# A graph transformer on one core: the indices of an edge pass copied once with its gathers unrolled, the fourth layer's attention run beside two passes, attention steps further apart

## The edit

1. In `sum_edges` and `max_edges` ScalarE copies the indices of all 416 edge tiles at the start of the pass, in one instruction, in place of one copy of 4 for each batch. GpSimd's 416 gathers of a pass are written out one by one, in place of 8 or 4 unrolled batches and a loop; a gather waits only for its row buffer, of which there are as many as before.
2. Layer 3's attention is no longer run after the convolutions. Its totals half (`MixTotals`) is carried by the first pass of the second convolution, and its rows half (`MixRows`) by the second pass: a node tile for every fourth batch, so 25 tiles in 104 batches, with its steps as phases of lags 0 to 7. Its weights and tiles lie in `sums_t`, which is free at that time.
3. In `attention` (now used by layers 0 and 1) later steps come first in a slot, and the lags between steps are larger.

The diff, cut to its core:

```diff
@@ sum_edges @@
-        index = sb("index", [128, NB, K], I32)
+        index = sb("index", [128, ET_MAIN], I32)
...
         @block.gpsimd
         def _(pool):
-            def gather(q, j):
-                pool.wait_ge(indexed, q + 1)
-                pool.sem_inc(batch_begun, 1)
-                if not (isinstance(q, int) and q < NB):
+            pool.wait_ge(indexed, 1)
+            for q in range(Q):
+                if q >= NB:
                     pool.wait_ge(rows_used, q - (NB - 1))
-                    pool.sem_inc(batch_begun, 1)
-                for k in range(K):
+                for t in range(q * K, (q + 1) * K):
                     nc.gpsimd.indirect_dma_start(
-                        out=rows[:, j, k, 0:D], out_offset=None, in_=table,
-                        in_offset=bass.IndirectOffsetOnAxis(ap=index[:, j, k:k + 1].bitcast(U32), axis=0),
-                    ).then_inc(gathered[j], 16)
-
-            run_slots(pool, Q, NB, [(0, gather)])
+                        out=rows[:, q % NB, t % K, 0:D], out_offset=None, in_=table,
+                        in_offset=bass.IndirectOffsetOnAxis(ap=index[:, t:t + 1].bitcast(U32), axis=0),
+                    ).then_inc(gathered[q % NB], 16)
 
         @block.scalar
         def _(act):
-            def number(q, j):
-                if not (isinstance(q, int) and q < NB):
-                    act.wait_ge(gathered[j], (q - j) * (16 * K // NB))
-                nc.scalar.copy(index[:, j, :], records[:, bass.ds(q * K, K), 0]).then_inc(indexed, 1)
+            nc.scalar.copy(index[:], records[:, 0:ET_MAIN, 0]).then_inc(indexed, 1)
...
@@ max_edges: the same for its gathers, and @@
-            run_slots(act, Q, NB, [(0, number), (0, make_steps), (1, move_breaks), (2, move_back)])
+            run_slots(act, Q, NB, [(0, make_steps), (1, move_breaks), (2, move_back)])
...
@@ attention, totals half @@
-                run_slots(pe, NT, U, [(0, products), (2, totals)])
+                run_slots(pe, NT, U, [(3, totals), (1, products)])
-                run_slots(act, NT, U, [(0, stage)] + ([(1, exp)] if feature else []))
+                run_slots(act, NT, U, ([(2, exp)] if feature else []) + [(0, stage)])
-                run_slots(dve, NT, U, [(0, take)] + ([(1, join)] if feature else []))
+                run_slots(dve, NT, U, ([(2, join)] if feature else []) + [(1, take)])
@@ attention, rows half @@
-                run_slots(pe, NT, U, [(0, queries), (1, mix), (2, turn), (3, output)])
+                run_slots(pe, NT, U, [(5, output), (4, turn), (2, mix), (0, queries)])
-                run_slots(act, NT, U, [(0, split), (2, move)])
+                run_slots(act, NT, U, [(4, move)] + ([(1, exp)] if feature else []) + [(0, split)])
-                run_slots(dve, NT, U, ([(0, below), (1, join)] if feature else []) + [(1, share_out), (3, add)])
+                run_slots(dve, NT, U, [(5, add), (3, share_out)] + ([(2, join), (0, below)] if feature else []))
...
+def every_fourth(phase):
+    def run(q, j):
+        if j % 4 == 0 and not (isinstance(q, int) and q < 4):
+            phase(q, (q - j) // 8 * 2 + j // 4 - 1, j // 4)
+    return run
...
+class MixTotals:
...
+        return [(1, every_fourth(stage)), (4, every_fourth(exp))]            # ScalarE
...
+        return [(2, every_fourth(products)), (6, every_fourth(totals))]      # TensorE
...
+        return [(3, every_fourth(take)), (5, every_fourth(join))]            # VectorE
...
+class MixRows:
...
+        return [(0, every_fourth(queries)), (3, every_fourth(mix)), (5, every_fourth(turn)), (6, every_fourth(output))]
...
+        return [(1, every_fourth(split)), (2, every_fourth(exp)), (5, every_fourth(move))]
...
+        return [(1, every_fourth(below)), (2, every_fourth(join)), (4, every_fourth(share_out)), (7, every_fourth(add))]
...
@@ layer3 @@
+        room = sums_t[:].rearrange("p h n -> p (h n)")
+        mix = MixWeights(core, Carver(room), w["L3_mix_Wq"], w["L3_mix_Wkv"], w["L3_mix_Wproj"], w["L3_mix_bproj"])
+        beside = (MixTotals(core, "l3_mix_totals", x_t, mix, room[:, 2600:]), MixRows(core, "l3_mix_rows", x_t, mix, room[:, 2600:]))
...
-                    sum_edges(core, f"l3_edges{k}_{s}", source, *records, sums if k == 0 else sums[:, :, 0:D], counted=k == 0)
+                    sum_edges(core, f"l3_edges{k}_{s}", source, *records, sums if k == 0 else sums[:, :, 0:D], counted=k == 0,
+                              beside=beside[s] if k == 1 else None)
...
-    clear_semaphores(core)
-    linear_attention(core, "l3_mix", x_t, w["L3_mix_Wq"], (w["L3_mix_Wkv"],), w["L3_mix_Wproj"], None, None, w["L3_mix_bproj"], True, "max")
```

More of the change, by code:

```diff
@@ L526, in _ @@
             run_slots(dve, Q, NB, [(0, choose), (1, collect)] + ([] if beside is None else beside.vector_phases(dve)))
+            if beside is not None:
+                beside.vector_end(dve)
 def reuse(eng, sem, piece, j, buffers, unroll=U, each=1):
@@ L1655, in allocate, with sync, vector_end @@
             for n in ("ready", "diag_made", "own_made", "signs_made", "ranks_made", "ordered", "moved", "kept"))
+    def sync(self, sp):
+        pass
+    def vector_end(self, dve):
+        pass
     def scalar_phases(self, act):
@@ new lines, in wait_for_tile, with __init__, allocate, sync @@
+def wait_for_tile(eng, sem, q, before):
+    if not (isinstance(q, int) and q < 4 * before + 4):
+        eng.wait_ge(sem, q - 4 * before)
+class MixTotals:
+    def __init__(self, core, name, x_t, weights, room):
+        self.core, self.name, self.x_t, self.weights, self.room = core, name, x_t, weights, room
+    def allocate(self, c):
+        nc, name = self.core.nc, self.name
+        sb = Carver(self.room)
+        self.staged, self.kv_s = sb("staged", [128, 2, KC, TP]), sb("kv_s", [TP, 2, 2 * D + 1])
+        self.below_s, self.exp_s = sb("below_s", [TP, 2, D]), sb("exp_s", [TP, 2, D])
+        self.kv_p = c.enter_context(nc.psum_tensor(f"{name}_kv_p", [128, 512], F32))
+        self.total_p = c.enter_context(nc.psum_tensor(f"{name}_total_p", [128, KC, 512], F32))
+        self.landed, self.sources_staged, self.kv_made, self.kv_taken, self.below_made, self.exp_made, self.keys_done, self.keys_used = (
+            c.enter_context(nc.semaphore(f"{name}_{n}"))
+            for n in ("landed", "sources_staged", "kv_made", "kv_taken", "below_made", "exp_made", "keys_done", "keys_used"))
+    def sync(self, sp):
+        for tile, dram in self.weights.loads:
+            sp.dma_start(tile, dram).then_inc(self.landed, 16)
+    def scalar_phases(self, act):
+        nc = self.core.nc
+        def stage(q, t, b):
+            wait_for_tile(act, self.kv_made, q, 2)
+            nc.scalar.copy(self.staged[:, b, :, :], self.x_t[:, :, at(t)]).then_inc(self.sources_staged, 4)
+        def exp(q, t, b):
+            act.wait_ge(self.below_made, q)
+            nc.scalar.activation(self.exp_s[:, b, :], self.below_s[:, b, :], ACT.Exp).then_inc(self.exp_made, 4)
+        return [(1, every_fourth(stage)), (4, every_fourth(exp))]
+    def tensor_phases(self, pe):
+        nc = self.core.nc
+        pe.wait_ge(self.landed, 16 * len(self.weights.loads))
+        for h in range(KC):
+            nc.tensor.matmul(self.total_p[:, h, 0:D + 1], self.core.zeros[:], self.core.wide_zeros[:, 0:D + 1], start=True, stop=False,
+                             skip_group_check=True)
+        def products(q, t, b):
+            pe.wait_ge(self.sources_staged, q)
+            wait_for_tile(pe, self.kv_taken, q, 1)
+            for h in range(KC):
+                ins = nc.tensor.matmul(self.kv_p[0:TP, :], self.staged[:, b, h, :], self.weights.wkv[:, h, :], start=h == 0, stop=h == KC - 1)
+            ins.then_inc(self.kv_made, 4)
+        def totals(q, t, b):
+            pe.wait_ge(self.keys_done, q)
+            for h in range(KC):
+                ins = nc.tensor.matmul(self.total_p[:, h, 0:D + 1], self.kv_s[:, b, h * 128:(h + 1) * 128], self.kv_s[:, b, D:2 * D + 1],
+                                       start=False, stop=False, skip_group_check=True)
+            ins.then_inc(self.keys_used, 4)
+        return [(2, every_fourth(products)), (6, every_fourth(totals))]
+    def vector_phases(self, dve):
+        v = self.core.nc.vector
+        v.memset(self.kv_s[:, :, 2 * D:2 * D + 1], 1.0)
+        def take(q, t, b):
+            dve.wait_ge(self.kv_made, q)
+            wait_for_tile(dve, self.keys_used, q, 2)
+            v.tensor_copy(self.kv_s[:, b, 0:2 * D], self.kv_p[0:TP, :])
+            dve.drain().then_inc(self.kv_taken, 4)
+            v.tensor_scalar(self.below_s[:, b, :], self.kv_s[:, b, 0:D], 0.0, None, ALU.min)
+            dve.drain().then_inc(self.below_made, 4)
+        def join(q, t, b):
+            dve.wait_ge(self.exp_made, q)
+            v.scalar_tensor_tensor(self.kv_s[:, b, 0:D], self.kv_s[:, b, 0:D], 0.0, self.exp_s[:, b, :], ALU.max, ALU.add)
+            dve.drain().then_inc(self.keys_done, 4)
```

(114 more changed lines are left out.)

26 lines of the change are left out of this document (18 added, 8 removed).

## The program it belongs to

```python
def _L3_gnn_ref(x, edge_index, W1, b1, W2, b2, a):            # the fourth layer's convolution, in its core
    def _hconv(x, W, b, src, dst, n):
        xt = x @ W
        m = segment_sum(xt[src], dst, num_segments=n) * Binv[:, None]
        out = segment_sum(m[dst], src, num_segments=n) * Dinv[:, None]
        return out + b
    h = _prelu(_hconv(x, W1, b1, src, dst, n), a)
    h = _hconv(h, W2, b2, src, dst, n) + x
    return _prelu(h, a)

def _L3_mix_ref(x, Wq, Wkv, Wproj, bproj):                    # its attention: 8 heads of 32, linear in the rows
    q, k, v = heads(x @ Wq.T), heads(keys of x @ Wkv.T), heads(values of x @ Wkv.T)
    q = jax.nn.elu(q) + 1.0
    k = jax.nn.elu(k) + 1.0
    k_sum = k.sum(axis=2)
    D_inv = 1.0 / jnp.maximum(jnp.einsum('bhnd,bhd->bhn', q, k_sum), 1e-06)
    context = jnp.einsum('bhnd,bhne->bhde', k, v)
    attn = jnp.einsum('bhnd,bhde->bhne', q, context) * D_inv[..., None]
    return join(attn) @ Wproj.T + bproj

xn = _layernorm(x, axis=-1)
x = x + _L3_gnn_ref(xn, edge_index, ...) + _L3_mix_ref(xn[None], ...)[0]
x = x + _L3_ffn_ref(_layernorm(x, axis=-1)[None], ...)[0]
```

## The kernel as it stood

| | us |
|---|---|
| median of 3 runs | 8833.45 |
| profiled execution, its own time | 8826.06 |
| its span in the profile | 8824.3 |

### Its profile

How to read it: one execution, slowest core, us unless ns; L and a number is a source line. 1 busy time by engine, 2 the same in 40 slices (tenths; PEclk the granted TensorE clock), 3 DMA queues, 4 the chain that set the end, 5 groups by cost and what they waited for, 6 DMA issues and landing times. The chain is left out here.

```text
span 8824.3 us, 117057 instructions
## 1 busy us (share of the span) xinstructions
PE 5236.7 (59%) x22931; PEld 3670.6 (42%) x23042; DVE 4609.5 (52%) x12554; ACT 2122.7 (24%) x6536; POOL 4296.5 (49%) x4372
## 2 busy tenths in 40 slices
PE   2726677375778566775685544655545555455645
PEld 0104223264445434774473433644333333333434
DVE  8964665634663336776524533345545545454543
ACT  1002555243443212443234311210000000000222
POOL 4765664033773243662245600337767477677004
PEclk6968888687778658997795555777777777777768
DMA  0111332113331222221001000133343233434013
GB/s 11 4 25 23 90 88 71 54 50 91 105 104 26 67 69 71 82 83 37 3 19 14 8 0 0 61 91 105 104 102 105 71 112 105 102 105 101 22 42 107
DMA packets 324024, 558.00 MB, mean 63 GB/s; under 512 B 116962, under 2 KB 211684, under 8 KB 323428
## 3 DMA queue, kind: packets, MB, share of 16 engines
q0 software_dynamic: 190848, 444.00, 19.3%
q1 hardware_dynamic: 132964, 111.71, 4.6%
HBM read 483.88 MB, written 69.69 MB: 63 GB/s over the span
## 5 line engine op out<-in xcount | busy, mean ns | idle before, releaser
L496 PE MATMUL l_edges_psum<-l_edges_rows,l_edges_pick 128*125 128x256 f32 (+1 forms) x4160 | 1497.9, 523 | 1059.1 <-issue 677.8
L496 PEld LDWEIGHTS l_edges_psum<-l_edges_rows,l_edges_pick 128*125 128x125 f32 x4160 | 1020.0, 257 | 1485.0 <-issue 1132.6
L522 DVE TENSOR_TENSOR l_conv_sums<-l_conv_sums,l_edges_psum 125x257 f32 (+1 forms) x1664 | 702.3, 422 | 914.8 <-issue 515.8
L459 POOL DMA_INDIRECT l_edges_rows<-l_rows,l_edges_index x832 | 789.7, 949 | 465.7 <-ACT l_edges_index L471 231.6
L459 POOL DMA_INDIRECT l_edges_rows<-l_table_edges,l_edges_index x832 | 788.3, 948 | 327.5 <-issue 245.2
L522 DVE TENSOR_TENSOR l_sums<-l_sums,l_edges_psum 125x512 f32 (+1 forms) x832 | 460.3, 553 | 379.5 <-issue 328.7
L198 POOL DMA_INDIRECT src_groups_record_slots<-src_groups_rec_s,src_groups_slot_s x400 | 518.7, 1297 | 219.3 <-issue 116.7
L1787 POOL DMA_INDIRECT l_edges_rows<-l_messages,l_edges_index x416 | 400.9, 964 | 349.0 <-ACT l_edges_index L1799 238.4
L496 PE MATMUL l_edges_psum<-l_edges_scaled,l_edges_pick 128*125 128x512 f32 x832 | 435.2, 679 | 188.6 <-DVE l_edges_pick L512 167.7
L459 POOL DMA_INDIRECT l_edges_rows<-l_table_mid,l_edges_index x416 | 394.6, 949 | 218.2 <-issue 122.5
L459 POOL DMA_INDIRECT l_edges_rows<-l_table_nodes,l_edges_index x416 | 394.8, 949 | 217.1 <-issue 122.8
(11 more groups left out here) (949 smaller groups left out, 11115.0 us busy)
## 6 DMA issues: line engine op xcount, KB each, us to landing
l_edges_rows<-l_rows,l_edges_index POOLq DMA_INDIRECT x832, 2.7
l_edges_rows<-l_table_edges,l_edges_index POOLq DMA_INDIRECT x832, 2.8
l0f_e_w<-in_L_ffn_W SPq DMA_DIRECT2D x16, 512.0 KB, 9.8
l_edges_rows<-l_messages,l_edges_index POOLq DMA_INDIRECT x416, 2.7
l_edges_rows<-l_table_nodes,l_edges_index POOLq DMA_INDIRECT x416
l_edges_rows<-l_table_mid,l_edges_index POOLq DMA_INDIRECT x416, 2.8
src_groups_record_slots<-src_groups_rec_s,src_groups_slot_s POOLq DMA_INDIRECT x400, 2.6
l_rows<-l_norm_out_s SPq DMA_DIRECT2D x50, 112.0 KB
```

Source lines behind the costliest of these rows:

```text
L459: nc.gpsimd.indirect_dma_start(out=rows[:, j, k, 0:D], out_offset=None, in_=table, in_offset=bass.IndirectOffsetOnAxis(ap=index[:, j, k:k ...
L496: ins = nc.tensor.matmul(psum[0:TP, j % NP, k, 0:W], pick[:, j % 4, k, :], source, start=True, stop=True)
L522: v.tensor_tensor(total, total, psum[0:TP, j % NP, k, 0:W].unsqueeze(1), ALU.add)
```

## On the chip

New time over old: 0.9898, so faster.

| | before | after |
|---|---|---|
| median, us | 8835.63 (4 runs) | 8751.82 (4 runs, 8747.54 to 8754.69) |
| ratio to before | | 0.9898, 95% interval 0.9877 to 0.992 |
| span of the profiled execution, us | 8824.3 | 8752.5 |

What follows compares the result with a forecast made beforehand. GpSimd was taken to set the pace where the change acts in layer 3, 517 us of a pass of about 525. The sum was 8833 - 175 - 23 - 7 - 3 = 8625 us, between 8585 and 8685.

Steps and rivals of the forecast that it cites:

- The fourth attention leaves its place: 195 us.: Layer 3's attention: alone it holds the chip for 195 us with GpSimd idle, and this time disappears from there.
- The two passes have room for it, 20 us for both.: Layer 3's two carrying passes: 93 us of VectorE and 140 us of TensorE fit, tightly; minus 20, net 175 us.
- the 5 us each that were allowed: Ends of layer 3's two carrying passes: 5 us more for each drained end, the last tile running four to seven slots behind.
- the 5 us allowed for the work inside each pass: Layer 3's two carrying passes: 5 us allowed for each pass, apart from its drained end.
- reading VectorE's idle time in a pass, 97.3 us put down to TensorE, as room: Layer 3's last pass: VectorE waited 97.3 us for TensorE, cited in judging whether the attention fits; called tight.
- Layer 1's pass already carries as much.: Layer 1's pass: already carries a passenger, 337 us of VectorE and 406 us of TensorE within 537 us, same gathers.
- The wider steps give layer 0's attention 23 us and layer 1's 7 us.: Attention of layers 0 and 1: about half of layer 0's 46.6 us TensorE wait goes, 23 us; layer 1's 7 us.
- Unrolled gathers and freed index copies are worth 0 to 8 us.: Gather passes: unrolling buys almost nothing per gather; freed index copies give layer 2's pass 0 to 5 us, layer 1's perhaps 3.

## Looking back

### Why the prediction was wrong

The measured outcome is the sum of one gain and two losses: 194 us from the fourth attention that no longer runs by itself, minus 75 us in the two passes that carry it, most of it because VectorE became their limit, minus 48 us because layer 0's attention got slower by the new order of its steps. That is the 71 us between the two profiled executions; the medians differ by 84 us.

- *The fourth attention leaves its place: 195 us.* Right: from the end of the last pass to the end of the kernel 194.0 us were gained.
- *The two passes have room for it, 20 us for both.* Wrong, they took 17.9 and 56.7 us more. The ends, where the last tile drains out of the pass, cost 3.7 and 4.9 us, about the 5 us each that were allowed; what failed are the 5 us allowed for the work inside each pass: VectorE's adds, from first to last, took 12.6 and 52.1 us longer. The step that failed was reading VectorE's idle time in a pass, 97.3 us put down to TensorE, as room. Most of its idle time was its own: ahead of every second batch it stood still for 2.7 us while it loaded eight group numbers into registers, which no busy time shows; 52 such stops are about 141 us of the 227.6 us ahead of its adds. Counted as occupied, two batches took it 9.4 us of GpSimd's 10.0 us, so four batches left 1.2 us, and the passenger made them 22.5 us in the last pass in place of 20.0 us. With three quarters of these register loads left out, both passes came back to within 6 us of what they took without a passenger and the kernel took 8682.0 us; with TensorE's added matmuls left out in the last pass, that pass took 588.0 us in place of 591.1 us. So in the last pass it is VectorE, and not TensorE, that set the pace; for the other pass TensorE's share was not left out alone.
- *Layer 1's pass already carries as much.* The comparison misled. Its window of 537 us ended ahead of the pass's last adds, and busy sums don't give the price of a passenger: in layer 1's pass the passenger's two steps on VectorE were busy for 89 us and the pass's adds took 532.6 us from first to last; in the last pass the attention's rows were busy on VectorE for only 61 us and the adds took 574.9 us, against 522.8 us without a passenger. Layer 1's passenger fell into gaps: VectorE's idle time ahead of its picks was 0.4 us there, and in the last pass 32.7 us without and 32.4 us with the passenger. Why the one fills these gaps and the other doesn't, no run separates.
- *The wider steps give layer 0's attention 23 us and layer 1's 7 us.* Wrong in sign for both: layer 0's lost 48.3 us, layer 1's 5.7 us. The lags were read and the order within a slot was not. In layer 0, output and its add have the same lag, so the add must wait for TensorE in the same slot; and as the oldest steps come first, the join that TensorE needs next stands behind that add. Each tile then runs one round through both engines, 6.0 us in place of 4.1 us. With the join alone moved ahead of the add a tile took 3.6 us, the last add came at 877.9 us (889.3 us in the kernel before) and the kernel took 8692.1 us: the wider steps were worth about 11 us in layer 0, half of the 23 us, and the order cost more. In layer 1, which has no join, the rows half took 71.1 us from its first query matmul to its last add in place of 66.0 us, with the join moved as without; its cause stays open.
- *The clock was no term of the sum.* In the ring TensorE worked in pieces with about 2 us of idle time in each round, and its granted clock over the rows half was 0.67 (a mixture of the levels of 1.2 and 2.4 GHz), where it had been 0.94; the same matmuls were busy 109.7 in place of 71.9 us. With two matmuls of zeros for each tile put into the wait the clock from 800 to 875 us was 0.97, a tile took 5.0 us, and the kernel, with more work, took 8721.1 us: about half of the loss was the clock, by this estimate. The Trainium skill, TensorE: Matmul & The Clock Gate, "What's actually happening", says that the throttled state is the default and that activity releases it; this stretch agrees, 0.97 filled against 0.65 unfilled.
- *Unrolled gathers and freed index copies are worth 0 to 8 us.* About right: with the attention's steps put back, everything ahead of layer 3's third pass differs from the kernel before in the gathers and index copies alone, and it was 3.6 us shorter, no more than executions of one kernel differ. The gap of 0.30 us between two gathers is the same in unrolled code as in a loop. Layer 2's pass took 655.6 us before and 657.0 us after, from its first update on VectorE to its last.

The Trainium skill, Perfetto Trace Analysis, "Identifying the Most-Contended Engine", takes the engine of highest occupancy as the bottleneck. In the last pass after the change that is GpSimd, busy 398 us from 7690 to 8289 us, while VectorE is busy 329 us; the run with fewer register loads shortened this pass by 51 us without touching GpSimd's work, so here the measurement decides for VectorE.

Open is how the tile's loss in layer 0 splits exactly between ring (0.9 us) and clock (1.0 us), since the fill also takes its place in the ring and the clock of the unfilled stretch varied between executions (0.65 to 0.76 from 800 to 875 us). In the run with fewer register loads the gaps between adds got shorter as well, by 0.6 us in two batches; that the stops, 1.7 us shorter, would have been enough for the missing 1.25 us is worked out and not shown by a run of its own.

### What to carry to other kernels

Before work is put beside a loop, take the room of each engine from its timeline, from one period's first instruction to the next, and ask of each gap what the program does there: the register loads here (2.7 us ahead of every second batch) were the engine's own time, though the profile put them down to "issue" or to TensorE. When software pipelining is widened, check the order within a slot as well: a step that waits for another engine in the same slot must not stand ahead of one that this engine needs next, or the lags can cost more than they bring, as here (a tile took 4.1 us before, 6.0 us with the wider lags, 3.6 us with the join moved ahead as well).

### What the runs showed of the hardware

- Loading eight numbers from SBUF into VectorE's registers stopped it for 2.7 us, as long as six of its adds of 125x256 (0.42 us each); with two numbers in place of eight the gap was 0.95 us. The profile names it "issue" in one pass and a wait for TensorE in another.
- Adding matmuls made a kernel faster: two matmuls of zeros for each tile brought TensorE's granted clock from 0.65 (0.67 and 0.76 in two other executions without them) to 0.97 between 800 and 875 us, and the 25 tiles took 120.2 us from first to last add in place of 144.3 us.
